# Feed-forward stage on eight cores: order of the products at the end of a token block

**Profile.** One profiled execution on the slowest core, in us unless ns is written; L12 is line 12 of the kernel. 1 busy time (PEld: TensorE's weight loads), 2 busy tenths in 40 slices (PEclk: granted clock), 3 DMA queues, 4 the chain that ended last, 5 costly groups with the idle time before them and its releaser, 6 DMA issues.

```text
span 1033.3 us, 13313 instructions; the slowest of 8 cores (1019.8 to 1033.3 us)
## 1 busy us (share of the span) xinstructions
PE 996.9 (96%) x5001; PEld 730.7 (71%) x5001; DVE 642.9 (62%) x945; ACT 423.8 (41%) x1003; POOL 283.4 (27%) x208
## 2 busy tenths in 40 slices
PE   3999999999999999999999999999999999999998
PEld 2678787777887887888788788887878744444343
DVE  2887866778874563224334334546979866666795
ACT  2444334465644432121122113234442466666674
POOL 0011010021210232002202200233240299998601
PEclk9888888999999999999999999999999999999998
DMA  9903011321123700200110032079777505210101
GB/s 263 259 27 121 31 63 31 112 75 60 54 82 95 241 21 31 69 14 10 52 54 18 31 103 91 1 152 197 156 137 164 123 1 98 57 41 1 52 1 41
DMA packets 44106, 83.44 MB, mean 81 GB/s; under 512 B 4330, under 2 KB 4798, under 8 KB 43843
## 3 DMA queue, kind: packets, MB, share of 16 engines
q1 hardware_dynamic: 41924, 78.48, 28.2%
q10 hardware_dynamic: 2118, 4.11, 1.9%
HBM read 58.84 MB, written 15.80 MB: 72 GB/s over the span
## 4 chain that ended last, share of the span: by engine, by line
PE 87%; DVE 6%; DMA 3%; ACT 2%; issue 1%; SPq 1%; DVEq 0%; ACTq 0%
PE psum L72 19%; PE psum L73 18%; PE psum L74 18%; PE psum L1682 7%; PE psum L1123 6%; PE psum L1703 6%; PE psum L1687 2%; DMA qkv_xw<-x 2%; PE psum L714 2%; PE psum L752 2%; PE psum L697 2%; PE psum L731 1%; PE psum L678 1%; DMA l_rows_raw<-in_w_ada 1%; PE psum L685 1%
## 5 line engine op out<-in xcount | busy, mean ns | idle before, releaser
L1142 DVE TENSOR_REDUCE all_mx<-psum 128x1 f32<-128x512 f32 x256 | 161.6, 684 | 50.8 <-PE psum L1123 50.2
L1616 ACT ACTIVATE l_prob<-psum 128x512 f32<-128x512 f32 x256 | 130.9, 615 | 59.4 <-PE psum L1682 59.0
L918 ACT ACTIVATE ff_g<-psum,l_cols 128x512 f32<-128x512 f32 x64 | 44.0, 689 | 247.5 <-PE psum L74 247.5
L954 DVE CAST ff_gh<-ff_g 128x512 fp32r<-128x512 f32 x64 | 34.8, 544 | 173.4 <-ACT ff_g L918 171.0
L1595 POOL TENSOR_TENSOR l_acc<-l_acc,l_prob 128x2048 f32<-128x2048 f32 x27 | 126.4, 4681 | 7.6 <-ACT l_prob L1616 4.1
L72 PE MATMUL psum<-l_rows_hi,l_w_lo 128*128 128x512 f32 x208 | 82.8, 398 | 0.6 <-DVE l_w_lo L144 0.6
L73 PE MATMUL psum<-l_rows_lo,l_w_hi 128*128 128x512 f32 x208 | 81.4, 392 | 0.0
L74 PE MATMUL psum<-l_rows_hi,l_w_hi 128*128 128x512 f32 x208 | 81.4, 391 | 0.0
L72 PE MATMUL psum<-win_wqkv_hi,win_hl 128*128 128x512 f32 x180 | 78.0, 434 | 0.0
L1123 PE MATMUL psum<-all_kst,all_qst 96*128 96x512 f32 x192 | 74.7, 408 | 1.8 <-DVE all_mx L1142 0.9
L72 PE MATMUL psum<-ff_w_hi,ff_gl 128*128 128x512 f32 x192 | 75.7, 394 | 0.0
(11 more groups left out here) (229 smaller groups left out, 2101.6 us busy)
## 6 DMA issues: line engine op xcount, KB each, us to landing
ff_w_raw<-in_w_ff SPq DMA_DIRECT2D x5, 1024.0 KB, 16.3
win_xw<-in_x SPq DMA_DIRECT2D x16, 256.0 KB, 3.0
win_xres<-in_x SPq DMA_DIRECT2D x16, 256.0 KB, 2.8
x<-win_xo SPq DMA_DIRECT2D x16, 256.0 KB, 2.0
ff_xw<-x SPq DMA_DIRECT2D x16, 256.0 KB, 2.8
ff_xres<-x SPq DMA_DIRECT2D x16, 256.0 KB, 5.1
x<-ff_xo SPq DMA_DIRECT2D x16, 256.0 KB, 2.0
qkv_xw<-x SPq DMA_DIRECT2D x16, 256.0 KB, 6.0
```

What stands on the lines that cost most here:

```text
L918: act.activation(g[:, c_ % 2], ps_f[c_ % 2], ACT.Gelu_apprx_tanh, bias=cols[:, COL["b_ff1"] + c_:COL["b_ff1"] + c_ + 1]).then_inc(gelu_don ...
L954: dve.tensor_copy(gh[:, p], g[:, p]).then_inc(gh_done, 1)
L1142: dve.tensor_reduce(self.mx[:, p, col:col + 1], self.bank(at), AX.X, ALU.max).then_inc(self.done, 1)
L1616: act.activation(prob[:, kt % RING, h], ps_st[:, count(item, U, HG * kt + h) % BANKS, :], ACT.Exp).then_inc(exp_done, 1)
```

**Starting point.**

| | value |
|---|---|
| time, median of 3 (all) | 1036.45 us (1036.42 to 1036.87) |
| profiled execution, its own time | 1035.3 us |
| its span, slowest core (all cores) | 1033.3 us (1019.8 to 1033.3) |
| granted TensorE clock, core 0 / core 4 | 0.967 / 0.994 of full speed |
| TensorE busy | 996.9 us (96%) |
| VectorE busy | 642.9 us (62%) |
| ScalarE busy | 423.8 us (41%) |
| GpSimd busy | 283.4 us (27%) |

**Task.**

```python
# layer 0 (D = 512), per token
x = res + g_msa * (window_attention(x) @ W_out + b_out)
res = x
h = rmsnorm(x, scale2) * (1 + sc_mlp) + sh_mlp
h = gelu(h @ W_ff1 + b_ff1)        # 512 -> 2048, tanh form
h = h @ W_ff2 + b_ff2              # 2048 -> 512
x = res + g_mlp * h
# layer 1: styled layer norm, qkv, full attention over 2048 tokens, 16 heads, projection, residual
```

**Modification.** In the first three blocks the first up product of the next block is issued ahead of the last down product of the block (and not at the head of the next block). VectorE splits the gelu of that up product ahead of the gated products of the old block. ScalarE's order, the buffers and all amounts of work stay as they are.

```diff
                         wait(dve, hh_done, t + 1)
                         dve.tensor_tensor(to_l, hf[:, k % 2], to_h.bitcast(F32), ALU.subtract).then_inc(hl_done, 1)
-                    if b > 0:
+                    if b > 0 and c_ > 0:
                         split_gelu(dve, b, c_)
                     if (b, c_) in SPLIT_W:
                         weights.rest_lo(dve, SPLIT_W[b, c_])
+                if b < LAST:
+                    split_gelu(dve, b + 1, 0)
                 if b == 0:
                     dve.wait_ge(const_loaded, 32)
                 wait(dve, f2_mm, J * b + J)
@@
             for b in range(NB):
                 for c_ in range(J + 1):
-                    if c_ < J and (b > 0 or c_ >= FIRST):
+                    if c_ == J and b < LAST:
+
+                        up(pe, b + 1, 0)
+                    elif c_ < J and (c_ > 0 if b > 0 else c_ >= FIRST):
                         up(pe, b, c_)
 
                     if c_ in TURN and b > 0:
```

**Forecast.** TensorE, busy 96% of the span, was taken to bound the kernel where the change acts; removing three waits of 1.3 us gave 1036.45 - 3.8 = 1032.6 us, range 1031.0 to 1034.8.

**After the run.** The edit hardly moved the run time (-0.4%).

| | before | after |
|---|---|---|
| time, median of all runs | 1036.74 us (10 runs) | 1032.74 us (9 runs) |
| ratio | | 0.996, 95% interval 0.9949 to 0.997 |
| profiled execution's own time, span of the slowest core | 1035.3, 1033.3 us | 1033.78, 1031.7 us (core 1) |
| TensorE busy on the slowest core | 996.9 us, 96% | 999.3 us, 97% |
| first to last group of gated products, core 0 | 271.84 us | 264.33 us |

The change gains 4.0 us by the medians, 3.1 to 5.3 us by the interval. Medians are of all runs and ratios leave disturbed ones out, so the two can differ a little here and in the experiments. Lines from L1000 on stand two to five numbers further down in the kernel after: the gated products are L1007.

What follows compares the result with a forecast made beforehand.

Steps and rivals of the forecast that it cites:

- TensorE bounds the stage and stops only at block ends: In the changed stage: TensorE, busy 96% of the whole span, waits only at three block boundaries, 3.8 us in all.
- The wait comes from the split falling beside GpSimd's residual adds: At block ends: beside the adds the split's steps take 1.53 and 1.65 us, otherwise 0.42 and 0.69; TensorE stands 1.3 us.
- the moved up product create the room: At each boundary: one up product (about 2.7 us) moves ahead of the last down product; its gelu and split run beside that.
- The second split still meets the adds and has 1.5 us to spare: In the new block: the second split ends near 413.1 us, beside the adds, and is needed only near 414.7 us.
- The gated products were forecast to be 2 us ahead of need: At block ends: gated products start as early as before, the first done 2 us before the down product overwriting its bank.
- The forecast's way to a slower kernel: Second split or first normalised tile comes late behind the adds; TensorE waits 2 us per boundary, 1038.6 us; slower: chance 0.04.
- The size, 3 x 1.3 = 3.8 us: At the three block boundaries: three waits of 1.3 us go and none comes, 1036.45 - 3.8 = 1032.6 us.
- The gain should reach the end: Behind the stage: TensorE hardly idles there, so the stage's 3.8 us should shorten the whole kernel.

**Why the prediction was right.**

The forecast was 1032.6 us with a range of 1031.0 to 1034.8; measured were 1032.74 us. The cause was forecast rightly: TensorE stood at each block end because GpSimd's residual adds ran beside the split (the two VectorE steps that part the gelu's result into a high and a low half) and stretched it, and the change takes the split that TensorE waits for away from them. The adds follow the gated products, VectorE's four products of an ended block's sums with the gate. That the time came so close is partly luck: the stage gained more than forecast, and the rest of the kernel did not hand all of it on.

**TensorE bounds the stage and stops only at block ends: right.** Before the change it waited three times, 1.3 us each by the profile, for the split of the new block's first chunk. After the change the three waits are gone, and no other has come in the stage.

**The wait comes from the split falling beside GpSimd's residual adds: right, and shown.** This is the main cause. With both orders (TensorE's and VectorE's) left as they were and only the adds of a block held back until that split was done, the two steps of the split went from 1.53 + 1.65 us to 0.43 + 0.69 us, the waits vanished, and the kernel took 1019.00 us where the kernel before took 1024.71 on the same chip (another than that of the 1036.74 us, as for every run below that leaves a part out), a gain of 2.8 to 5.7 us. The time per block was then 89.04 us, exactly that of the whole change, against 90.62 us before. The Trainium skill, "SBUF — State Buffer", section "SBUF: two separate sides", says that VectorE and GpSimd share a pair of ports, that a VectorE operation with two SBUF inputs or in a 2-port mode and a GpSimd operation that reads SBUF exclude each other for a whole instruction, and that VectorE's own pair of ports waits for no other engine. The traces agree for the subtraction of the split, which has two SBUF inputs: beside the adds (1.3 us each) it grows from 0.69 to 1.65 us. The gated products, which read one operand from PSUM, take 2.48 us for four with adds running beside them and with none. The copy of the split, with one SBUF input, grows from 0.43 to 1.53 us; by that section only its 2-port mode would explain this, and no run here shows the mode.

**The change as two parts.** The prediction let the moved up product create the room in which the split is done. Shown is that the move of the split ahead of the gated products does it: with the split moved and TensorE's order left as it was, the kernel took 1019.05 against 1024.71 us. It holds the gated products back, and with them the adds, until the split is done. The moved up product alone, with VectorE's order left, made the kernel slower, 1030.92 us against 1024.71, since the down product then wanted its split one up product (2.7 us) earlier while the split still stood behind the gated products and beside the adds; TensorE waited 8.1 us instead of 3.8. In the pair, the move of the product lets the gated products start at once, and is worth 0.2 us per boundary (89.04 against 89.24 us per block).

**The second split still meets the adds and has 1.5 us to spare: right.** It took 1.54 + 1.66 us, ended at 417.27 us and was wanted at 418.56 us, 1.3 us later. The gated products were forecast to be 2 us ahead of need; the first was done about 1.8 us ahead. The forecast's way to a slower kernel, in which TensorE waits 2 us for work behind the adds, did not come to pass.

**The size, 3 x 1.3 = 3.8 us: too small for the stage, near the total.** From mark to mark, the stage gained 4.8 us, 1.6 us per boundary. The profile counts idle time from the end of the last matmul record (0.39 us long) to the start of the next. In a running stream matmuls start every 0.23 us and overlap, so a stop also costs the overlap: the starts on both sides of the old wait lie 1.70 us apart, where 0.23 us is usual, a loss of 1.47 us (kernel before, core 0):

```profile
411.50 0.39 PE L74 MATMUL psum<-l_rows_hi,l_w_hi 128*128 128x512 f32 x1
...
413.20 0.51 PE L72 MATMUL psum<-l_w_hi,ff_gl 128*128 128x512 f32 x1 [1.31 <-DVE ff_gl L956]
```

The next three matmuls start 0.34, 0.24 and 0.23 us apart, another 0.1 us. The Trainium skill, "TensorE: Matmul & The Clock Gate", section "Step-by-step: what each phase is for", says the same of the overlap: the drain of one matmul runs under the next, so that an isolated one costs more than one in a stream. The total moved by 4.0 us, with an interval of 3.1 to 5.3 us that holds both 3.8 and 4.8.

**The gain should reach the end: only in part, as far as the traces show.** In the profiled executions the slowest core (core 0 before, core 1 after) gained 1.6 us from the first to the last instruction, 1033.3 to 1031.7 us. Of this the stage gained 4.8 us. The stages ahead of the first block's end took 1.4 us more (406.6 us before; 410.7 us after, less the 2.7 us of the up product that now comes first), and the change does not touch them. From the last group of gated products to the end core 1 took 356.7 us where core 0 had taken 354.9 us, 1.8 us more. The waits of TensorE there are nearly the same; what differs is its granted clock, which fell on five of eight cores after the change and on one before it. Such a fall comes on one to five cores of every kernel of this case. With one profiled execution of each kernel it stays open whether the change makes it likelier, and whether such falls are the 0.8 us between the stage's gain and that of the medians.

**What to carry to other kernels.**

Where a short VectorE operation on SBUF operands takes about 1 us longer in one place than elsewhere, look for a GpSimd operation beside it, and ask which of the two the bottleneck engine waits for; holding the GpSimd work back by one semaphore wait, with no change of order elsewhere, gave the same time per block (89.04 us) as the reordering of two engines. A product issued ahead of time on TensorE is of no use, and can do harm, when the step that follows it on another engine keeps its place in that engine's order: here it made three waits of 1.3 us into three of 2.7 us. Price a stop of TensorE by the distance of the starts around it, or by a mark that comes once per block, rather than by the idle time in the profile: here 1.6 us against 1.3.

**What the runs showed of the hardware.**

A pause of TensorE can cost more than its length. With the up product moved alone, the pauses had a length of 2.7 to 2.8 us, and in or behind some of them the granted clock fell. Core 4 of that kernel, in stretches around its third boundary (us, PE busy, PEld, DVE, ACT, POOL with counts, granted clock, DMA share, GB/s):

```profile
578.50:581.00 2.50, 2.50 (x12) 1.83 (x10) 2.50 (x5) 0.00 (x0) 1.74 (x2) 1.00 0.00 0
581.00:584.00 3.00, 0.31 (x2) 0.20 (x2) 2.96 (x3) 0.69 (x1) 3.00 (x3) 0.84 0.45 175
584.00:587.00 3.00, 3.00 (x8) 2.32 (x9) 2.36 (x5) 0.00 (x0) 2.21 (x3) 0.50 0.45 175
587.00:590.00 3.00, 3.00 (x9) 2.34 (x8) 0.00 (x0) 0.00 (x0) 0.00 (x0) 0.52 0.34 87
590.00:593.00 3.00, 3.00 (x15) 2.48 (x14) 0.00 (x0) 0.60 (x1) 0.00 (x0) 1.00 0.00 0
```

The clock went from 2.4 to 1.2 GHz before the pause ended and stayed there for 5 to 6 us behind it, matmuls stood 0.43 instead of 0.23 us apart, and the last block took 92.14 us where core 0, with the same pauses and no fall, took 89.30 us. In that execution five of eight cores (1, 3, 4, 5 and 6) had at least one such block, 1.5 to 2.8 us longer than the same block of core 0. In the kernel before, with pauses of 1.3 us, no core's blocks show it: from the first to the last group of gated products all eight take 271.7 to 271.8 us. Such falls add to what the three longer pauses of the moved product alone would give (3 x 1.4 = 4.2 us); its ratio of 1.0047 says 4.8 us, with an interval too wide (1.0 to 8.6 us) to tell their share.

A fall does not need so long a pause. Core 1 and core 0 of the kernel after, in the same stretch of the last stages, 280 to 295 us behind their last group of gated products:

```profile
955.00:970.00 15.00, 14.15 (x73) 4.31 (x71) 10.33 (x3) 9.08 (x18) 14.65 (x4) 0.89 0.34 89
954.33:969.33 15.00, 13.95 (x79) 4.80 (x82) 10.41 (x3) 10.20 (x21) 14.33 (x4) 1.00 0.32 90
```

In this stretch and the 2 us before it TensorE waits 0.8 us once and 0.2 to 0.3 us a few times on both cores, yet the clock of core 1 fell to 1.2 GHz for some 3 us and that of core 0 did not. Over the six profiled kernels 18 of 48 cores show this fall. Those 18 take 355.9 to 357.3 us from their last group of gated products to the end, the 30 others 354.0 to 355.5 us, on average 1.7 us less.
